# The last routed expert layer in 12 tiles of two 64-row halves instead of 15 tiles of 128 rows

**Profiler page.** How to read it: one execution, slowest core, us unless ns; L and a number is a source line. 1 busy time by engine, 2 the same in 40 slices (tenths; PEclk the granted TensorE clock), 3 DMA queues, 4 the chain that set the end, 5 groups by cost and what they waited for, 6 DMA issues and landing times.

```text
span 463.7 us, 6788 instructions
## 1 busy us (share of the span) xinstructions
PE 431.8 (93%) x2287; PEld 252.1 (54%) x2287; DVE 241.1 (52%) x552; ACT 170.1 (37%) x351; POOL 91.7 (20%) x102
## 2 busy tenths in 40 slices
PE   7997998998997999989999989899889999999993
PEld 5553232334222755757777556657666746666663
DVE  5399897884951564222222067875865323333331
ACT  2604675773788241023333742321012211111110
POOL 3595000000000007600000277300000701111112
PEclk9999999999999999989999999999997999999998
DMA  6259695442344805289972231810000462211000
GB/s 206 79 109 123 115 132 158 149 138 84 117 138 167 312 1 170 102 261 300 314 260 68 82 102 57 308 68 0 3 0 1 159 206 63 59 58 45 13 18 0
DMA packets 33432, 55.01 MB, mean 119 GB/s; under 512 B 5493, under 2 KB 22135, under 8 KB 33272
## 3 DMA queue, kind: packets, MB, share of 16 engines
q1 hardware_dynamic: 30504, 47.23, 36.1%
q0 software_dynamic: 2896, 7.36, 4.7%
HBM read 32.55 MB, written 16.54 MB: 106 GB/s over the span
## 4 chain that ended last, share of the span: by engine, by line
PE 69%; DVE 11%; POOL 5%; issue 5%; DMA 5%; ACT 2%; SPq 2%; POOLq 0%; DVEq 0%; ACTq 0%
PE ps L1389 43%; DVE MX L1040 5%; PE ps L1504 5%; POOL sorted_x L700 5%; PE ps L1485 3%; PE ps L1450 3%; PE ps L1606 2%; DMA R<-NMT 2%; PE ps L1405 2%; PE ps L1576 2%; PE ps L1700 2%; SPq L514 2%; PE ps L1723 1%; PE ps L1375 1%; DMA sorted_x<-rows_all,slot 1%
## 5 line engine op out<-in xcount | busy, mean ns | idle before, releaser
L1389 PE MATMUL ps<-R 128*128 (+1 forms) x520 | 157.3, 447 | 2.6 <-DVE R L1244 1.8
L1389 PEld LDWEIGHTS ps<-R 128*128 128x128 f32 x520 | 94.7, 192 | 38.5 <-issue 27.4
L1040 DVE TENSOR_REDUCE MX<-ps 128x1 f32<-128x512 f32 x128 | 79.6, 682 | 8.0 <-PE ps L1450 7.9
L803 ACT ACTIVATE R<-ps 128x512 f32<-128x512 f32 x128 | 66.7, 604 | 25.9 <-PE ps L1485 25.7
L1205 DVE TENSOR_TENSOR R<-ps,R 128x176 f32<-128x176 f32 (+1 forms) x38 | 18.2, 480 | 92.3 <-PE ps L1389 49.7
L700 POOL DMA_INDIRECT sorted_x<-rows_all,slot x24 | 24.1, 1003 | 195.6 <-DVE slot L1168 188.9
L1450 PE MATMUL ps<-R 96*128 96x512 bf16 x128 | 47.3, 382 | 4.0 <-DVE MX L1040 2.6
L1485 PE MATMUL ps<-R 99*128 99x512 bf16 x128 | 45.4, 380 | 3.6 <-DMA R<-NMT 1.6
L877 ACT ACTIVATE R<-ps 128x176 f32<-128x176 f32 (+1 forms) x38 | 16.3, 428 | 66.8 <-PE ps L1389 66.7
L1389 PE MATMUL ps<-XT,R 128*128 128x512 f32 x88 | 38.8, 595 | 0.0
L1504 PE MATMUL ps<-R 128*32 128x512 f32 x256 | 34.1, 604 | 0.6 <-ACT R L803 0.6
(11 more groups left out here) (195 smaller groups left out, 468.4 us busy)
## 6 DMA issues: line engine op xcount, KB each, us to landing
R<-in_ffn SPq DMA_DIRECT2D x16, 512.0 KB, 4.7
R<-in_ffn SPq DMA_DIRECT2D x20, 352.0 KB, 3.1
sorted_x<-blank SPq DMA_DIRECT2D x8, 514.0 KB, 5.9
R<-in_gate SPq DMA_DIRECT2D x1, 4096.0 KB, 14.7
R<-sorted_x SPq DMA_DIRECT2D x15, 257.0 KB, 2.7
R<-R SPq DMA_DIRECT2D x48, 64.0 KB, 2.7
R<-R SPq DMA_DIRECT2D x24, 128.0 KB, 6.1
sorted_x<-blank SPq DMA_DIRECT2D x12, 256.0 KB, 2.2
```

The source lines that it names most:

```text
L803: s.activation(PT[:, i % NPT, :], ps[:, bank, :], ACT.Exp, scale=1.0 / HD ** 0.5)\
L1040: v.reduce_max(MX[:, u, h, qt:qt + 1], ps[:, bank, :], AX.X).then_inc(drained[bank], 1)
L1389: ins = t_.matmul(out, lhsT, rhs, start=n == 0, stop=n == len(pairs) - 1, **kw)
```

**Old kernel.**

| | before |
|---|---|
| median of 3 runs (lowest to highest) | 461.67 us (460.81 to 464.2) |
| profiled execution, its time and its span | 465.51 us, span 463.7 us |
| TensorE matmul (PE) busy | 431.8 us, 93% of the span |
| VectorE (DVE), ScalarE (ACT), GpSimd (POOL) busy | 241.1, 170.1, 91.7 us |
| mean granted TensorE clock | 0.981 of full speed |
| chain that ended last | PE 69%, DVE 11%, POOL 5%, issue 5%, DMA 5% |
| DMA traffic in the last fifth of the span | 0 to 63 GB/s in seven of eight 11.6 us slices, 206 GB/s in the first of them |

**Task.**

```python
def _L1_ffn_ref(hidden_states, router_w, gate_w, up_w, down_w):
    H, I, E = (256, 512, 8)
    ...
    route = jax.nn.sigmoid(x @ router_w)
    max_ind = jnp.argmax(route, axis=1)
    max_prob = jnp.take_along_axis(route, max_ind[:, None], axis=1)
    out = jnp.zeros_like(x)
    for e in range(num_experts):
        mask = (max_ind == e)[:, None]
        h = jax.nn.silu(x @ gate_w[e]) * (x @ up_w[e])
        out = out + jnp.where(mask, h @ down_w[e], 0.0)
    out = out * max_prob
    return out.reshape(hidden_shape)
```

**Change tried.** The tile of 128 rows becomes two halves of 64 rows that may belong to different experts. Each half is a matmul with 64 columns of stationary data that writes its own 64 partitions of PSUM, so the two halves stand side by side on the array's columns, each with its own expert's weights as moving data. With 64-row pieces 8 + 15 = 23 halves cover every case, thus 12 tiles. Each expert's first 64 rows have a fixed place: experts 0 to 3 make up tiles 0 and 1, which are found by one-hot products and now run through to their down products before tile 2's rows are waited for; experts 4 to 7 are the second halves of tiles 2 to 5. The other 15 halves are spare ones whose expert is known only at run time. In tiles 6 to 10 both halves are spare: the first half's weights are addressed by a register as before, the second half's weights (512 KB each of gate, up and down) are fetched from HBM by DMAs whose address comes from a register, into two buffers each. A tile's rows come in two loads. `place` computes the slots in a longer chain of VectorE instructions, with the one-hot matrix of tile 0 made ahead of it and that of tile 1 behind it. The slots' filler products (`keep_warm`) go from 12 to 7. Away from the layer, a few steps change order: the transposes ahead of the linear attention move into the end of the shared expert, and `scores(1, 3)`, `transposes(3, 0)` and `decay_scores(6)`, `(7)` are placed differently.

```diff
-NT1 = B * S // P + E - 1
+SUB = P // 2
+SPARE1 = B * S // SUB - 1
+NT1 = (E + SPARE1 + 1) // 2
+FOUND = 2
+PAIRED = E - 2 * FOUND
+COPIED = NT1 - 1 - FOUND - PAIRED
...
+def halves_of(j):
+
+    if j < FOUND:
+        return ("fixed", 2 * j), ("fixed", 2 * j + 1)
+    if j < FOUND + PAIRED:
+        return ("spare", j - FOUND), ("fixed", j - FOUND + 2 * FOUND)
+    h = 2 * (j - FOUND - PAIRED) + PAIRED
+    return ("spare", h), ("spare", h + 1) if h + 1 < SPARE1 else ("blank", E - 1)
+
+
+def rows_of_half(kind, n):
+
+    return SUB * {"spare": n, "fixed": SPARE1 + n, "blank": SPARE1 + E}[kind]
...
+    for key, i in (("eg", 0), ("eu", 0), ("eg", 1), ("eh", 0), ("eu", 1), ("ed", 0), ("eh", 1), ("ed", 1)):
+        u.add((key, 1, i))
...
+        copies = {"eg": [part(W, 1024 * i, KT, I1) for i in range(2)],
+                  "eu": [part(R3, 1024 * i, KT, I1) for i in range(2)],
+                  "ed": [part(R3, 2048 + 1024 * i, I1 // P, H) for i in range(2)]}
...
+            copied_expert = {}
+
+            def copy_expert(i, kinds):
+
+                j = NT1 - 1 - COPIED + i
+                if i not in copied_expert:
+                    h = halves_of(j)[1][1]
+                    copied_expert[i] = sp.value_load(owner[1][0:1, h:h + 1], min_val=0, max_val=E - 1)
+                for kind in kinds:
+                    if i >= 2:
+                        wait_filled(sp, (kind, 1, j - 2))
+                    sp.dma_start(copies[kind][i % 2], sources[kind][:, :, bass.ds(copied_expert[i], 1), :])\
+                        .then_inc(copied[kind][i % 2], 16)
...
+                    for c, (kind, h) in enumerate(halves_of(j)):
+                        first = rows_of_half(kind, h)
+                        sp.dma_start(rows[SUB * c:SUB * c + SUB, j % ring, :], sorted_x[n][first:first + SUB, :])\
+                            .then_inc(sorted_loaded[n][j % ring], 16)
...
+                    if n == 1:
+                        if i == 0:
+                            sp.wait_ge(owners_done, 2)
+                            wait_filled(sp, ("op", 1, 1))
+                            wait_filled(sp, ("ex", 1, FOUND - 1))
+                        if i < 2:
+                            copy_expert(i, ("eg", "eu", "ed"))
+                        if 2 <= i - 6 < COPIED:
+                            copy_expert(i - 6, ("eg", "eu"))
+                        if 2 <= i - 7 < COPIED:
+                            copy_expert(i - 7, ("ed",))
...
+                def find(i):
+                    for e in range(2):
+                        ins = v.scalar_tensor_tensor(
+                            row_of[:, i, :].rearrange("p (t r) -> p t r", t=T)[:, :, SUB * e:SUB * e + SUB],
+                            eq[:, :, 2 * i + e:2 * i + e + 1].to_broadcast([P, T, SUB]), -1.0,
+                            iota_i[:, 0:SUB].unsqueeze(1).to_broadcast([P, T, SUB]), ALU.add, ALU.is_equal)
+                    ins.then_inc(first_found, 1)
...
+                    link(v.scalar_tensor_tensor(eq, rank, 1.0, one[0], ALU.add, ALU.mult))
+                    find(0)
+                    link(v.tensor_tensor(above, total.unsqueeze(2).to_broadcast([P, E, SPARE1]),
+                                         spare_steps[:].unsqueeze(1).to_broadcast([P, E, SPARE1]), ALU.is_gt))
+                    link(v.reduce_sum(tiles, above, AX.X))
+                    link(v.tensor_tensor(cnt, below[:], tiles.unsqueeze(1).to_broadcast([P, E, E]), ALU.mult))
+                    link(v.reduce_sum(base, cnt, AX.X))
+                    link(v.scalar_tensor_tensor(base, base, SUB / P, spare_base[:], ALU.mult, ALU.add))
+                    link(v.scalar_tensor_tensor(pos, rank, SUB - 0.5, base.unsqueeze(1).to_broadcast([P, T, E]),
+                                                ALU.is_ge, ALU.mult))
+                    v.tensor_tensor(pos, rank, pos, ALU.add).then_inc(drained[bank], 1)
+                    wait_drained(dve, ("rank", n))
+                    link(v.tensor_tensor(rest, one[0], pos, ALU.mult))
+                    link(v.reduce_sum(slot_f, rest, AX.X))
+                    v.tensor_tensor(slot[:, 0, :], slot_f, low, ALU.add).then_inc(slots_done, 1)
+                    find(1)
...
+                    for j in () if n == 0 else range(FOUND) if i == FOUND + 1 else (i - 3,):
+                        if not (FOUND if i > FOUND + 1 else 0) <= j < nt:
+                            continue
+                        dve.wait_ge(sorted_loaded[1][j % 8], 32 * (j // 8 + 1))
...
             decay_scores(5)
+            decay_scores(6)
             dve.wait_ge(bias_added, 3)
             take_moments(3, 0, [("op", 0, pr) for pr in range(2)], add=True)
-            decay_scores(6)
+            decay_scores(7)
             scale_rows(3, 0)
-            decay_scores(7)
             dve.wait_ge(bias_added, 4)
...
+                def half_weights(j, kind, w):
+
+                    out = []
+                    for c, (what, e) in enumerate(halves_of(j)):
+                        i = j - (NT1 - 1 - COPIED)
+                        if what != "spare":
+                            out.append(w[:, :, e, :])
+                        elif c == 0:
+                            out.append(w[:, :, bass.ds(expert[j], 1), :])
+                        else:
+                            out.append(copies[kind][i % 2])
+                    return out
+
+                def half_products(j, kind, out, lhsT, w):
+                    i = j - (NT1 - 1 - COPIED)
+                    if 0 <= i < COPIED:
+                        wait_copied(kind, i)
+                    ws = half_weights(j, kind, w)
+                    for k in range(w.shape[1]):
+                        for c in range(2):
+                            ins = t_.matmul(out[SUB * c:SUB * c + SUB, :], lhsT[:, P * k + SUB * c:P * k + SUB * c + SUB],
+                                            ws[c][:, k], start=k == 0, stop=k == w.shape[1] - 1, skip_group_check=True)
+                    return ins
+
+                def wait_copied(kind, i):
+                    pe.wait_ge(copied[kind][i % 2], 16 * (i // 2 + 1))
...
+                first = 0
+                if n == 1:
+                    first = FOUND
+                    for i in range(FOUND):
+                        turn_rows(i)
+                    choose_expert(0)
+                    for key, w in ups:
+                        up_products(0, key, w)
+                    choose_expert(1)
+                    up_products(1, *ups[0])
+                    turn_hidden(0)
+                    up_products(1, *ups[1])
+                    down_products(0)
+                    turn_hidden(1)
+                    down_products(1)
...
+                        if (c, t) == (1, TB - 1):
+                            transposes(2, 0)
+                        for m in range(MS):
+                            if t == 0:
+                                wait_drained(pe, up_key(c, m))
+                            ins = t_.matmul(ps[:, bank, H * e:H * e + H], HS[:, m, tok(t)], sd0[:, m, :],
+                                            start=m == 0, stop=m == MS - 1)
...
             outputs(1, 1)
+            scores(1, 3)
             project_out(1, 0)
-            scores(1, 3)
-            transposes(3, 0)
             outputs(1, 2)
             outputs(1, 3)
+            transposes(3, 0)
             project_out(1, 1)
...
-            keep_warm(("ex", 1, 0), 12, 4)
+            keep_warm(("ex", 1, 0), 7, 4)
```

More of the change, by code:

```diff
@@ L65, in up_key @@
     return "su" if m < FULL else "sg", c, m
-Routed = namedtuple("Routed", "lg one eq pos cnt tiles ends base own_of own_f slot_f")
+def halves_of(j):
[7 more added lines that the diff above has]
+    return SUB * {"spare": n, "fixed": SPARE1 + n, "blank": SPARE1 + E}[kind]
+Routed = namedtuple("Routed", "lg one eq rest low pos above cnt tiles ends base own_of own_f slot_f")
 class Uses:
@@ L122 @@
 EARLY = 2
-FOUND = 2
 SHARED_BANKS = (0, 1, 2, 3, 4, 5, 7)
@@ L134, in plan_linear @@
     for kt in range(KT):
-        u.add(("xt", 2, 0, kt), kt)
+        u.add(("xt", 2, 0, kt), 3 * kt)
     for m in range(KT):
@@ L144, in plan_linear @@
     for pr in range(2):
-        u.add(("kt", 0, pr), 2 + pr)
+        u.add(("kt", 0, pr), 6 + pr)
     for bank in range(SCORE_BANKS):
@@ L168, in plan_linear @@
         u.add(("xt", 3, 0, kt), 5 + kt)
-    u.add(("op", 1, 1), 5)
+    u.add(("op", 1, 1), 0)
     for pr in range(2):
-        u.add(("xp", 3, 1, pr), pr)
+        u.add(("xp", 3, 1, pr), 1 + pr)
     u.add(("r", 1), 7)
-    u.turn = 2
+    u.turn = 3
     u.add(("rank", 1))
@@ L245, in plan @@
         u.add(("ex", 1, i))
-    for i in range(NT1 + 3):
-        if 0 <= i - 1 < NT1:
+    for key, i in (("eg", 0), ("eu", 0), ("eg", 1), ("eh", 0), ("eu", 1), ("ed", 0), ("eh", 1), ("ed", 1)):
+        u.add((key, 1, i))
+    for i in range(FOUND, NT1 + 3):
+        if FOUND <= i - 1 < NT1:
             u.add(("eg", 1, i - 1))
             u.add(("eu", 1, i - 1))
```

(149 more changed lines are left out.)

4 lines of the change are left out of this document (1 added, 3 removed).

**Estimate beforehand.** TensorE was taken as the last layer's limit, with time set by the tiles behind the wait and that wait's end. 17.5 + 4.3 - 2.3 - 0.6 - 1.5 = 17.4 us gained gave 444.5 us, range 440 to 451.

**Effect.** The kernel now needs 2.6% less time.

| | before | after |
|---|---|---|
| median (lowest to highest), runs side by side | 462.89 us (460.81 to 464.2) | 451.36 us (450.57 to 452.32) |
| ratio after/before, 95% interval | | 0.9737 (0.9686 to 0.9789) |
| profiled execution, time and span | 465.51 us, 463.7 us | 451.35 us, 449.6 us |
| TensorE (PE) busy | 431.8 us, 93% | 417.3 us, 93% |
| HBM read over the span | 32.55 MB | 39.63 MB |

The kernel is 2.6% faster, 11.5 us by the medians. The forecast was 444.5 us, a gain of 17.4 us, in a range of 440 to 451 us: the direction holds, the gain is two thirds of the one forecast, and the time lies 0.4 us above the range.

A forecast was written before the change was run, and what follows sets the result against it.

The forecast's parts named there:

- three tile periods of TensorE less: Last layer, behind the wait for sorted rows: ten periods remain of 13, 3 x 5.82 = 17.5 us gained.
- Halves side by side: Last layer's products: two 64-column halves overlap, keeping columns streamed per tile; one after another, twelve tiles pay 5.16 us more each.
- The ragged end: End of the halves' overlap in the last layer: 0.15 us a tile, 1.5 us lost over ten tiles.
- The longer slot chain: VectorE ahead of the slots: eight linked instructions become about eleven, plus a 512-element pair; 2.3 us lost.
- Moving the found tiles' 4.3 us into the wait: Two found tiles' hidden rows and down products, 2 x (0.44 + 1.72) us, move into the sorted-rows wait; 4.3 us gained.
- of which one was counted: Loop start in the last layer: the wait for tile 2's turned rows is no longer covered, 0.6 us lost.
- Fetched weights with two periods to spare: Weight copies in the last layer: 1.5 MB a tile needs about 5.5 us, under a period, with two periods to spare.
- The moved steps of the linear attention, counted as zero: Reordered steps of the linear attention, outside the last layer: no effect on the time, zero us.
- 19.7 us were forecast: From tile 2's turned rows to the end: gains of 17.5 and 4.3 us, less 0.6 and 1.5 us.

**Why the prediction was right in direction and 6 us too large.**

The main cause of the gain is three tile periods of TensorE less. The kernel before with 12 tiles of 128 rows instead of 15, and nothing else changed, took 446.5 us against 464.1 us (ratio 0.960): 17.7 us, where 17.5 us were counted from the period of 5.82 us. That term was right, and so was its ground, that in the kernel before TensorE's loop has no gap and everything behind the wait for sorted rows is paid in full. The other terms, the halves and the found tiles above all, cost more or gave less than was counted.

- **Halves side by side: right; their price: half of what it is.** The forecast drew on the softmax attention, where eight float32 instructions on four column tiles took 1.06 us together. In the last layer the period rose from 5.82 to 6.12 us, not to 11 us. The ragged end was counted once, at 0.15 us a tile; it is paid twice, with 0.15 us in the products (5.31 against 5.16 us) and with 0.15 us in the full-width transposes behind them (0.37 against 0.22 us). With full-width products in the changed kernel, which give the second halves the wrong expert's weights, the period was 5.82 us again, and the stretch from VectorE's write of the slots to the last scaled output rows, 96.7 us before and 83.0 us after, was 3.8 us shorter than with the halves. The Trainium skill ("TensorE: Matmul & The Clock Gate", section "Measured speedup vs the span model") gives the span of packed tiles as that of one matmul plus about 4 ns for each further one. This case agrees that halves overlap almost fully (5.31 us for products that would take twice 5.16 us one after the other), but the 16 pairs of instructions of a period would by that cost some 0.06 us, an estimate from the Trainium skill's figure, where the period shows 0.30 us.

- **The longer slot chain: right.** 2.3 us were counted for more VectorE instructions ahead of the slots; from the ranks to the slots it went from 1.79 to 3.84 us, 2.05 us more.

- **Moving the found tiles' 4.3 us into the wait: the step that failed most.** The forecast put the hidden rows and down products of the two found tiles into the wait for the sorted rows, and took that wait to be long enough. It wasn't: in the kernel before TensorE was idle for only 0.34 us when the rows came. The changed kernel starts the one-hot products earlier, 2.14 us ahead of the slots instead of 1.45 us behind them. But from their start the found tiles' work takes 20.20 us instead of 14.25: 4.3 us more were counted, 0.78 us is a wait for VectorE's copy of hidden rows, and most of the rest is the price of the halves (19.55 us with full-width products). So the found tiles' down products end 18.06 us after the slots, the rows could be used after 16.0 us, and 2.0 us stick out of the wait. The loop also starts with nothing left to fill the time in which ScalarE copies the turned rows: two gaps of 0.56 us, of which one was counted. With the found tiles put back into the old order the stretch from the slots to the end was 2.7 us longer, so the move is worth 2.7 us in that run and not 4.3. By its rows 1.5 us of these come from TensorE's clock, which was 0.50 behind an idle time of 3.7 us there, a thing the forecast hadn't in it, and 0.35 us from a longer wait for a fetched weight.

- **Fetched weights with two periods to spare: wrong, by 1.3 us.** The weights that the second halves fetch from HBM were counted at the rate of one large load, 4,096 KB in 14.7 us or 285 GB/s. That rate was about right: from 421 to 425 us the DMA engines moved 229 to 341 GB/s. But from 416 to 420 us they moved nothing, as SyncE issues in order: tile 10's gate copy stood behind a down copy that waited for its buffer until 418.88 us, left at 420.17 us and landed too late (5.91 us after its issue), and TensorE idled 1.34 us. With the down copies issued one step later the idle time was gone, and the stretch 1.30 us shorter.

- **The moved steps of the linear attention, counted as zero: wrong, in the kernel's favour.** Moved alone, in the kernel before, they gave 462.0 against 464.1 us (ratio 0.996, interval 0.994 to 0.999), 2.1 us by the medians and 0.4 to 3.0 by the interval. Which of them does it wasn't taken apart. Where they give it in the changed kernel too, its time came that much nearer to the forecast by luck.

The account in the profiled executions: from ranks to slots +2.05 us; from slots to tile 2's turned rows, 16.04 to 18.06 us, +2.0; from there to the last output rows, 80.62 to 64.90 us, -15.7, where 19.7 us were forecast. Of the 4.0 us missing in the last part 1.5 are the period, 1.3 the wait for weights, 0.6 the second gap. Most of the other 0.6 us is the price of the halves behind the last full period: from the hidden rows of the last tile but one to the last output rows it takes 6.78 us (from 436.01) instead of 6.26 (from 450.40), and 6.26 us again with full-width products. The layer as a whole gives 11.65 us. If the moved steps give in the changed kernel the 2.1 us that they gave alone, which no run shows, it is 13.7 us in all. The timed runs give 11.5 us by the medians, with an interval of 9.8 to 14.5 us (the ratio 0.9686 to 0.9789 on 462.89 us), and 12.8 us against the 464.1 us of the kernel before in its 17 later runs.

**What to carry to other kernels.**

Work moved into a wait is free only up to the wait's length: look first at how long the engine really stood idle in it, lay its new schedule beside the time at which the wait would have ended, and look at what used to cover the first gap behind it. A queue that issues in order needs its waits checked one against the other, not only its bytes against its rate: a copy whose buffer is free can stand behind one whose buffer isn't. Column tiles with different weights can halve the granularity of a routed layer for 5% of its period here; count the ragged end wherever halves meet a full-width instruction.

**What was not expected of the hardware.**

With the found tiles put back into the old order TensorE stood idle for 3.66 us ahead of tile 2's rows, up to 375.66 us. Its granted clock was 0.87 in the window from 374 to 376 us, 0.50 (1.2 of 2.4 GHz) in the next and 0.77 from 378 to 380 us. A low clock comes without such an idle time too: in the kernel before it was also 0.50 from 352 to 356 us, where TensorE was busy throughout and had no gap over 0.8 us in the 10 us ahead. So these rows show the low clock behind the idle time, and not that the idle time is all it takes. In the changed kernel, where TensorE was busy for 1.23 of the 2 us from 374 to 376 us and for 1.44 from 378 to 380 us, the clock stayed at 1.00, as these windows of it show:

```profile
374.00:376.00 2.00, 1.23 (x10) 0.56 (x6) 0.69 (x1) 0.00 (x0) 0.00 (x0) 1.00 0.75 200
376.00:378.00 2.00, 1.99 (x17) 1.18 (x18) 0.00 (x0) 0.00 (x0) 0.00 (x0) 1.00 0.76 213
378.00:380.00 2.00, 1.44 (x8) 0.58 (x10) 0.00 (x0) 0.38 (x1) 0.00 (x0) 1.00 0.73 217
```

The pair of transposes behind column-tiled products takes 0.37 us in the chain instead of 0.22 us: half of the price of the halves in a period shows on the next full-width instructions and not on the products themselves.
